# Causal attention and the dense feed-forward of layer 2: from two looped stages to one unrolled pipeline

**Profile.** One profiled execution on the slowest core, in us unless ns is written; L12 is line 12 of the kernel. 1 busy time (PEld: TensorE's weight loads), 2 busy tenths in 40 slices (PEclk: granted clock), 3 DMA queues, 4 the chain that ended last, 5 costly groups with the idle time before them and its releaser, 6 DMA issues. The chain is left out here.

```text
span 1678.0 us, 29853 instructions
## 1 busy us (share of the span) xinstructions
PE 1388.8 (83%) x8304; PEld 1223.2 (73%) x8305; DVE 896.0 (53%) x2317; ACT 630.0 (38%) x1320; POOL 550.5 (33%) x915
## 2 busy tenths in 40 slices
PE   1699999971299939999999982898888897499998
PEld 1699989861288828888888861787777786488887
DVE  3577677751345452222222223476757664488787
ACT  0355455530233343232323221344434443444443
POOL 1466677764400021111111105665646431000000
PEclk7799899985599969999999995599989999799999
DMA  3112222220663111111111113112212101312120
GB/s 85 49 54 78 62 63 62 61 62 19 251 213 100 63 38 48 50 50 50 45 49 50 51 45 95 41 55 58 60 58 60 43 26 45 107 46 70 48 66 26
DMA packets 115446, 109.20 MB, mean 65 GB/s; under 512 B 30512, under 2 KB 102765, under 8 KB 115341
## 3 DMA queue, kind: packets, MB, share of 16 engines
q1 hardware_dynamic: 103261, 77.40, 15.3%
q0 software_dynamic: 12080, 30.59, 5.9%
HBM read 68.66 MB, written 38.97 MB: 64 GB/s over the span
## 5 line engine op out<-in xcount | busy, mean ns | idle before, releaser
L1341 POOL DMA_INDIRECT expert_x<-xn_scratch,expert_ids x72 | 71.1, 988 | 450.5 <-DMA expert_ids<-table_scratch 204.5
L1393 PE MATMUL expert_y_ps<-expert_w,expert_gatedT 128*128 x576 | 136.3, 380 | 1.0 <-DVE expert_y L1461 1.0
L123 PE MATMUL expert_h_ps<-expert_w_hi,expert_xT 128*128 x288 | 120.7, 419 | 0.0
L2377 DVE SCALAR_TENSOR_TENSOR dense_acc<-dense_y_ps,kept_gates,dense_acc 128x256 f32<-128x256 f32 x256 | 106.0, 476 | 20.8 <-PE dense_y_ps L125 20.3
L1465 DVE TENSOR_TENSOR expert_xT<-expert_x_ps,expert_xT 128x256 fp32r<-128x256 f32 x72 | 30.6, 425 | 159.2 <-ACT expert_xT L1423 159.2
L125 PE MATMUL expert_h_ps<-expert_w_hi,expert_xT 128*128 x288 | 114.2, 396 | 0.0
L124 PE MATMUL expert_h_ps<-expert_w_lo,expert_xT 128*128 x288 | 114.1, 396 | 0.0
L1393 PEld LDWEIGHTS expert_y_ps<-expert_w,expert_gatedT 128*128 128x128 f32 x576 | 103.8, 190 | 12.5 <-issue 1.4
L1454 DVE TENSOR_TENSOR expert_gated<-expert_h_ps,expert_act_h 128x512 f32<-128x512 f32 x72 | 49.8, 692 | 115.6 <-PE expert_h_ps L125 115.6
L123 PE MATMUL shared_h_ps<-shared_xT,shared_w 128*128 128x512 f32 x128 | 51.0, 399 | 56.2 <-DVE shared_xT L1225 56.2
L559 POOL TENSOR_TENSOR cross_shifted<-cross_masked,cross_rowmax 128x1232 f32<-128x1232 f32 x32 | 72.1, 2252 | 57.5 <-DVE cross_rowmax L908 57.3
(11 more groups left out here) (299 smaller groups left out, 4335.7 us busy)
## 6 DMA issues: line engine op xcount, KB each, us to landing
y_scratch<-expert_y SPq DMA_DIRECT2D x72, 128.0 KB, 1.9
expert_w_lo<-in_L_ffn_ew POOLq DMA_DIRECT2D x16, 512.0 KB
cross_x<-in_x SPq DMA_DIRECT2D x32, 128.0 KB, 2.2
cross_x_again<-in_x SPq DMA_DIRECT2D x32, 128.0 KB, 2.1
x_scratch<-cross_x SPq DMA_DIRECT2D x32, 128.0 KB, 1.7
xn_scratch<-cross_xn SPq DMA_DIRECT2D x32, 128.0 KB, 2.8
xn1T_scratch<-cross_xn1T SPq DMA_DIRECT2D x32, 128.0 KB, 2.7
shared_xT<-xn1T_scratch SPq DMA_DIRECT2D x8, 512.0 KB, 3.9
```

Source lines behind the costliest of these rows:

```text
L123: pe.matmul(out, left[0], right[0], start=start, stop=False, skip_group_check=True)
L1341: pool.indirect_dma_start(out=x[:, i, :], out_offset=None, in_=k.xn[:, :], in_offset=bass.IndirectOffsetOnAxis(ap=ids[:, i:i + 1], axis=0) ...
L1393: mm = pe.matmul(y_ps[:, i, 0:D], gatedT[:, i, c * P:(c + 1) * P], w3[:, bass.ds(expert * (H0 // P * D) + c * D, D)], start=(c == 0), stop ...
L2377: ins = dve.scalar_tensor_tensor(out=acc[:, g, j, :], in0=y_ps[:, j, 0:D], scalar=k.gates[:, bass.ds(tile(t, j) * X + e, 1)], in1=so_far, ...
```

**Old kernel.**

| | before |
|---|---|
| timed runs, median (lowest to highest) | 1687.24 us (1682.97 to 1692.9) |
| span of the profiled execution | 1678.0 us |
| PE busy | 1388.8 us, 83% |
| PEld (weight loads) busy | 1223.2 us, 73% |
| DVE busy | 896.0 us, 53% |
| ACT busy | 630.0 us, 38% |
| POOL busy | 550.5 us, 33% |
| mean granted TensorE clock, share of full speed | 0.897 |

**Task.**

```python
normed = _rmsnorm(hidden_states, norm_w)
v_pool = jnp.concatenate([normed, memory_state], axis=1)
q = jnp.einsum('bsh,oh->bso', normed, q_w)
k = jnp.einsum('bth,oh->bto', v_pool, k_w)
logits = jnp.einsum('bsd,btd->bst', q, k) * scale
...
logits = jnp.where(mask[None], logits, -jnp.inf)
attn = jax.nn.softmax(logits, axis=-1)
h_tilde = jnp.einsum('bst,bth->bsh', attn, v_pool)
alpha = jax.nn.sigmoid(jnp.einsum('bsh,oh->bso', hidden_states, gate_w) + gate_b)
return (1.0 - alpha) * hidden_states + alpha * h_tilde
...
gate_full = jnp.einsum('bsk,bske->bse', topk_w, onehot)
h = jax.nn.gelu(jnp.einsum('bsd,edh->bseh', x, W1) + b1, approximate=False)
y = jnp.einsum('bseh,ehd->bsed', h, W2) + b2
expert_out = jnp.einsum('bse,bsed->bsd', gate_full, y)
shared = jax.nn.gelu(x @ Ws1 + bs1, approximate=False) @ Ws2 + bs2
return expert_out + shared
...
x = x + jnp.tanh(g_xattn[1]) * _L1_xattn_ref(_layernorm(x, axis=-1), ctx_1024, ...)
x = x + jnp.tanh(g_ffn[1]) * _L1_ffn_ref(_layernorm(x, axis=-1), L1_ffn_gate_W, ...)
```

**Change tried.** One function, `causal_and_dense`, takes the place of both. All steps are unrolled, with constant semaphore counts. A step moves 32 attention tiles by one lag and, from step 11 on, does five of 160 dense units; a unit is one of nine experts, or the bias, for a pair of tiles (256 tokens), with the hidden product of one unit beside the output product of the unit two before. The x3 of a pair stays in SBUF, and its turned form is split there. Query products are made for a pair of tiles, with 256 columns; context keys lie right behind a tile's own keys and share their chunks. Gates are turned, stored, and read back on all partitions; GpSimd multiplies them into the hidden activations, so that all experts add up in one PSUM bank and VectorE adds x3 once for a pair. The diff, cut to its core:

```diff
-    k.x3 = nc.dram_tensor("x3_scratch", (T, D), F32, kind="Internal").ap()
-    k.xn4T = nc.dram_tensor("xn4T_scratch", (D, T), F32, kind="Internal").ap()
+    k.gatesT = nc.dram_tensor("gatesT_scratch", (NT // 2, E, 2 * P), F32, kind="Internal").ap()
...
-        causal_attention(nc, a, k)
-        dense_experts(nc, a, k, out)
+        causal_and_dense(nc, a, k, out)
...
+        X = E + 1
+        PAIR = 2 * P
+        PAIRS = NT // 2
+        UNITS = X + 1
+        SLOTS = 5
+        DENSE = 11
...
+            def spread_gates(m):
+                sp.wait_ge(gatesT_ready, m + 1)
+                sp.dma_start(k.gatesT[m, :, :], gatesT[0:E, m % 2, :]).then_inc(gatesT_stored, 16)
+                sp.wait_ge(gatesT_stored, 16 * (m + 1))
+                if m == 0:
+                    sp.wait_ge(W_lo, 3)
+                if m >= 2:
+                    sp.wait_ge(gated_ready, E * (m - 1))
+                sp.dma_start(gates_all[:, m % 2 * (E * PAIR):(m % 2 + 1) * (E * PAIR)],
+                             k.gatesT[m, :, :].rearrange("e n -> (e n)").partition_broadcast(P)
+                             ).then_inc(gates_loaded[m % 2], 16)
...
+                if e == 0:
+                    pool.wait_ge(gates_loaded[m % 2], 16 * (m // 2 + 1))
+                pool.wait_ge(gelu_ready, hidden_count(g))
+                pool.tensor_tensor(act_h[:, i, :], act_h[:, i, :],
+                                   gates_all[:, (m % 2 * E + e) * PAIR:(m % 2 * E + e + 1) * PAIR], ALU.mult
+                                   ).then_inc(gated_ready, 1)
...
             def queries(t):
...
+                        mm = three_passes(pe, mm_ps[:, c * PAIR:(c + 1) * PAIR],
+                                          [part[:, kk, c * P:(c + 1) * P] for part in qk],
+                                          [part[:, side(t), kk, own(t):own(t) + PAIR] for part in keysT],
                                           start=(kk == 0 and c == 0), stop=(kk == KD - 1))
...
             def score(t):
...
+                n = (pos(t) + 1) * P + (EVEN if pos(t) < POS - 1 else 0)
+                q_parts = [[part[:, kk, query_cols(t)] for part in qT] for kk in range(KD)]
+                for at in range(0, n, BANK):
+                    end = min(at + BANK, n)
                     for kk in range(KD):
+                        mm = three_passes(pe, logits_ps[:, at:end], q_parts[kk],
+                                          [part[:, side(t), kk, own(t) + at:own(t) + end] for part in keysT],
+                                          start=(kk == 0), stop=(kk == KD - 1))
+                    if at == 0:
+                        mm = pe.matmul(logits_ps[:, 0:P], ident[:, :], above[:, :], start=False, stop=True,
+                                       skip_group_check=True)
...
+            def dense(st, j):
+                g = slot(st, j)
+                if g is None:
+                    return
+                if g < PAIRS * UNITS and g % UNITS < X:
+                    hidden(g)
+                if g >= 2:
+                    product(g - 2)
...
+            def hidden(g):
...
+                if n > 1:
+                    pe.wait_ge(gelu_ready, n - 1)
...
+                    mm = three_passes(pe, hid_ps[:, 0:PAIR], [part[:, e, kk, :] for part in W1],
+                                      [part[:, m % 3, kk, :] for part in xT],
+                                      start=(kk == 0), stop=(kk == KD - 1))
...
+                if u == 0 and m:
+                    pe.wait_ge(y_ready, m)
+                if u < X:
+                    n = hidden_count(g)
+                    pe.wait_ge(h_lo, n)
+                    for j in range(2):
+                        mm = three_passes(pe, y_ps[:, j * D:(j + 1) * D],
+                                          [part[:, (n - 1) % 2, j * P:(j + 1) * P] for part in h_parts],
+                                          [part[:, e, :] for part in W2],
+                                          start=(u == 0 and j == 0), stop=False)
...
+            def body(st):
...
+            def gelu(st, j):
...
+                    act.wait_ge(hid_done, n)
+                    if n > 2:
+                        act.wait_ge(h_lo, n - 2)
+                    act.activation(act_h[:, (n - 1) % 2, :], hid_ps[:, 0:PAIR], ACT.Gelu, bias=b1[:, e:e + 1]
+                                   ).then_inc(gelu_ready, 1)
+                if g is not None and g >= 1 and (g - 1) % UNITS < X and g - 1 < PAIRS * UNITS:
+                    g -= 1
+                    n = hidden_count(g)
+                    if g % UNITS:
+                        act.wait_ge(gated_ready, gated_count(g))
+                    else:
+                        act.wait_ge(gelu_ready, n)
+                    if n > 2:
+                        act.wait_ge(y_done, product_count(n - 2))
+                    act.activation(h_parts[0][:, (n - 1) % 2, :], act_h[:, (n - 1) % 2, :], ACT.Copy
+                                   ).then_inc(h_hi, 1)
...
+            def body(st):
+                t = tile(st, 2)
+                if t is not None:
+                    normalise(t)
+                t = tile(st, 5)
+                if t is not None:
+                    exponent(t)
+                t = tile(st, 8)
+                if t is not None and t % 2:
+                    exp_logits(t)
+                gelu(st, 0)
+                t = tile(st, 2)
+                if t is not None:
+                    turned_h_hi(t)
+                t = tile(st, 7)
+                if t is not None:
+                    normalise_x3(t)
+                gelu(st, 1)
+                t = tile(st, 3)
+                if t is not None:
+                    tanh(t)
...
```

More of the change, by code:

```diff
@@ L171, in freed, with __init__, take @@
         return self.last(name, t, lag)
+class Lease:
+    def __init__(self):
+        self.freed = None
+    def take(self, eng, sem, count):
+        if self.freed:
+            eng.wait_ge(*self.freed)
+        self.freed = (sem, count)
 class Named:
@@ L1473, in _ @@
             pipeline(dve, TILES, DEPTH, 4, lambda at: run(at, (11, copy_y), (8, gate), (6, x_lo)))
[L1476 to L1545, removed]
@@ L1548, in causal_attention @@
[L1548 to L1590, removed]
-        tanh_z = s.sb("tanh_z", [P, 4, D])
[L1592 to L1623, removed]
@@ L1679, in causal_attention @@
-        GROUPS = sum(groups(p) for p in range(POS))
-        def groups_before(t):
-            return t.round * GROUPS + sum(groups(p) for p in range(t.slot))
-        def half(t):
-            return t.round % 2
-        def keys_at(t, kk, start, n):
-            return bass.ds(half(t) * (KD * S) + (kk * S + start), n)
+        hid_ps = s.ps("hid_ps", [P, BANK])
+        y_ps = s.ps("y_ps", [P, BANK])
+        (qw_loaded, gate_loaded, ctxT_loaded, rest_loaded, dense_loaded) = s.sems(
+            "qw_loaded gate_loaded ctxT_loaded rest_loaded dense_loaded")
@@ new lines, in causal_and_dense, with pos, batch, side @@
+        gatesT_stored = s.sem("gatesT_stored")
+        gates_loaded = [s.sem(f"gates_loaded{i}") for i in range(2)]
+        y_stored = [s.sem(f"y_stored{i}") for i in range(2)]
+        LAST = 2 * (PAIRS - 1) + DENSE + 2
+        def pos(t):
+            return t % POS
+        def batch(t):
+            return t // POS
+        def side(t):
+            return batch(t) % 2
+        def groups(t):
+            return -(-(pos(t) + 2) // 4)
+        def groups_before(t):
+            return sum(groups(i) for i in range(t))
@@ L1691, in causal_attention, with tile, steps @@
+        def tile(st, lag):
+            t = st - lag
+            return t if 0 <= t < NT else None
+        def steps(body):
+            for st in range(LAST + 1):
+                body(st)
         block = s.block()
@@ L1712, in _ @@
-            pipeline(sp, NT, DEPTH, POS,
-                     lambda at: run(at, (1, load), (11, store_x3), (12, store_xn3T)))
-            for i in range(4):
-                sp.wait_ge(x3_stored[i], 16 * (NT // 4))
-                sp.wait_ge(xn3T_stored[i], 16 * (NT // 4))
+                if t >= 2:
+                    sp.wait_ge(part1_ready, t - 1)
+                sp.dma_start(x1[:, t % 2, :], k.x1s[t * P:(t + 1) * P, :]).then_inc(x1_loaded[t % 2], 16)
+            def spread_gates(m):
[9 more added lines that the diff above has]
+                             ).then_inc(gates_loaded[m % 2], 16)
@@ new lines, in body @@
+            def body(st):
+                t = tile(st, 0)
+                if t:
+                    load(t)
+                t = tile(st, 9)
+                if t is not None and t % 2:
+                    spread_gates(t // 2)
+                for j in range(SLOTS):
+                    g = slot(st, j)
+                    if g is not None and g >= UNITS and g % UNITS == 1:
+                        store(g // UNITS - 1)
+            steps(body)
+            for i in range(2):
+                sp.wait_ge(y_stored[i], 16 * (PAIRS // 2))
@@ L1789, in _ @@
```

(248 more changed lines are left out.)

1080 lines of the change are left out of this document (492 added, 588 removed).

**Estimate beforehand.** TensorE was taken to bound the changed stretch: 20 us preparation, 100 of attention alone, 26 shared steps of 17 and 55 of dense tail give 617 us where 678 were. Kernel forecast 1632 us, between 1575 and 1700.

**Outcome.** The kernel now needs 0.75% less time.

| | before | after |
|---|---|---|
| timed runs, median (lowest to highest) | 1690.37 us (1682.97 to 1701.35) | 1680.4 us (1668.83 to 1687.01) |
| span of the profiled execution | 1678.0 us | 1682.5 us |
| PE, DVE, ACT, POOL busy | 1388.8, 896.0, 630.0, 550.5 us | 1379.6, 826.5, 702.0, 601.7 us |

The ratio of after to before is 0.9925, with a 95% interval of 0.9901 to 0.995: faster by 0.75%, where 3.3% was forecast, with a range of 1575 to 1700 us. The two profiled executions are not of the median: the untouched stages end at 1001 us in the one before and at 1018 us in the one after, with a mean granted clock of 0.91 and 0.89 up to there. So the stretch that was changed is compared from those points on: 677 us before, 664.5 us after.

The account below looks back on a forecast made before the run.

Parts of the forecast that it names:

- TensorE is the limit, and the seam is worth removing: Changed stretch: TensorE busy 562 of the last 678 us; the seam between stages holds 15 us of TensorE work in 40.
- 20 us of preparation and 100 us of attention alone; 55 us of dense steps at the end: Unshared parts: 20 us preparation, 11 attention steps of about 9 us, 6 to 7 dense steps alone at the end.
- A shared step takes 17 us: 15 us of TensorE work, and some waiting: 26 shared steps: 7.7 us of attention plus ten blocks of six matmuls, 15 us; about 17 with in-order waits.
- the bad case: Shared steps: all four table loads fall between hidden products, 21 us a step, about 1730 us; chance of slower 0.18.
- About 500 us of TensorE work remain: Changed stretch: TensorE work left after savings on queries and context keys and 5 us more for hidden products.
- ScalarE's table loads are the new danger: ScalarE in shared steps: two to four loads, 2.6 to 5.1 us a step, beside nearly 10 us of other work.
- Wide queries save 58 us: Query products: 384 matmuls of 128 columns 0.21 us apart become 192 of 256 columns 0.12 us apart, 58 us less.
- Hidden products at half the width cost 5 us more: Dense units' hidden products: twice as many at half the width, taken as 5 us more TensorE work.

**Why the direction was right and the size was not.**

The main cause of the measured outcome is the depth of the new pipeline. The merged stage removes the seam between the two stages and half of the query matmuls, and gives most of it back in the 26 shared steps, in which attention and dense units run side by side. There the output product of a dense unit stands at the head of TensorE's queue and waits, 49 us in all, for the last link of the unit's chain across ScalarE, GpSimd, ScalarE and VectorE, which the two slots between hidden and output product do not cover; and behind waits of TensorE the granted clock falls to 0.5, for 34 us in all. With the output product three slots behind its hidden product instead of two, one buffer more for it, and nothing else changed, the kernel took 1599.4 us, ratio 0.9505, against 1680.4 us and 0.9925 for the change as it was made: 4.2 points, or 71 us of 1690 (each ratio is to the kernel before as measured beside it). The stretch that was changed took 677 us before, 664.5 us after, and 594.5 us with the third slot: 70 of 82.5 us had been given back.

Point by point, with the stretch from the end of the untouched stages on, 677 us before, forecast 617, measured 664.5 us (the forecast holds a slip of a few us: 617 is 61 us less than 678, not 58, and 1632 is 55 less than 1687):

- *TensorE is the limit, and the seam is worth removing.* Right. TensorE was busy 414 of the 473 us of the shared steps. The seam, 45 us with 14 us of TensorE work, is gone.
- *20 us of preparation and 100 us of attention alone; 55 us of dense steps at the end.* Nearly right one by one: 18, 110 and 63.5 us. Together they came out 16.5 us above the forecast, of the 47.5 us by which the stretch was missed.
- *A shared step takes 17 us: 15 us of TensorE work, and some waiting.* This is the term that failed: 18.2 us a step, 473 us against 442, which is 31 of the 47.5 us. TensorE was busy for 15.9 us of a step and idle for 2.3. The prediction added up the work of each engine and put 2 us of waiting on top as a lump; it did not follow one unit through the engines in their fixed orders, and it took the 15 us as a time that waits do not change. The chain was named only for the bad case, with the wrong cause. With a third slot a step took 405 / 26 = 15.6 us, with 14.8 us of TensorE work at a granted clock of 1.00: the 15 us of work could be had, but not with two slots.
- *About 500 us of TensorE work remain.* It was 538 us, and 509 with the third slot. That the second comes near is in part luck: the queries saved less than was forecast and the dense products cost more, as said below, while savings that the sum had no term for made up for it. Counted in the traces from each matmul's start to the next one's (or to its own end, where a wait follows), the transposes of the attention take 40 us where 62 were, in part because 10 us of them instead of 22 fall into stretches with a granted clock of 0.5.
- *ScalarE's table loads are the new danger.* Wrong. The count was within the stated two to four (56 loads, two a step; Tanh needs none), but with Tanh in Gelu's place, and so without those loads, the kernel took 1669.38 us, ratio 0.9893, about 0.3% better than with them, with intervals that overlap; with a third slot as well it gained nothing over the third slot alone (0.9529 against 0.9505). Half of the loads stand ahead of Exp, behind which ScalarE waits 66 us for row maxima anyway; the others did not lengthen TensorE's wait, which was 53.3 us without loads and 54.4 us with them. The Trainium skill, "ScalarE: Activation LUTs", section "What ACT_TABLE_LOAD costs", gives 1283 ns for a load and about 1380 ns more for a drain; the trace agrees on the load (1283 ns), and shows no drain: one load runs from 1310.18 to 1311.46 us, ScalarE's instruction before it ends at 1310.16, and the next activation starts at 1311.47.
- *The gates now cost a link.* The prediction did not price it. A multiplication of 128 x 256 takes 0.74 us on GpSimd, but it also stands behind GpSimd's other work: for one unit whose output product TensorE waited for, it began 3.6 us after its Gelu had ended. Of these, though, ScalarE's next step for the unit lost only 0.33 us to the gate, since it stands behind the next unit's Gelu in ScalarE's own queue; over the shared steps that step waited 28 us for the gate. With the multiplication left out, and two slots as they were, the kernel took 1645.01 us, ratio 0.9696: 2.3 of the 4.2 points. Before the change the gate was a multiply-add on VectorE behind the output product, and TensorE was busy for 60 of 60 us in the steady dense stretch.
- *Wide queries save 58 us.* Mis-sized by a factor of two: with 128-column queries put back the kernel took 1697.68 us, ratio 1.0075, so they save about 25 us. The rows for 128 columns were read in a stretch with a granted clock of 0.5 (1.2 GHz), those for 256 columns at 1.0 (2.4 GHz); at full clock both start 0.11 to 0.12 us apart, so between these two widths only the number of matmuls counts.
- *Hidden products at half the width cost 5 us more.* Too low, but how much of it is the width stays open. Counted from start to start as above, the hidden products take 103 us before, 130 us after and 119 us with the third slot, 16 to 27 us more. The output products, whose number and width the change left alone, rise too: from 104 us to 117, and 110 with the third slot. So a part is the price of short blocks between other work, which the prediction did not have: where TensorE changes from a transpose to a hidden product at 1319.70 us, the first matmul starts 0.21 us ahead of the second, not 0.12.
- *Slower, about 1730 us, if the loads fall on the chain.* It did not come about: without any loads the kernel was hardly faster. A chain did hold TensorE up, but by other links.

What stays open is how the 29 us of busy time that the third slot saved divide: by the estimate from the 34 us at a granted clock of 0.5, some 17 us are clock, and of the other 12 about 4 us are blocks that start anew after a wait, but no run parts them. Nor does a run part the links of the chain that remain without the gate.

**What to carry to other kernels.**

When stages are merged into one unrolled pipeline, write down one unit's way through all engines, with the work that stands ahead of it in each queue, and give it slots and buffers until the consumer at the limiting engine hardly waits; here one slot and one buffer more were worth 71 us, more than the merge itself. Work moved to an idle engine is not free if it becomes a link of that chain. And before two rows are compared for price, look up the granted clock of both stretches.

**What the runs showed of the hardware.**

- fp32r matmuls of 128 and of 256 columns start the same time apart, 0.11 and 0.12 us at a granted clock of 1.0; at 0.5 a query of 128 columns takes 0.21 us.
- 56 function table loads, 72 us of ScalarE's time, cost the kernel about 5 us, with intervals that overlap: the shared steps took 472 us without them and 473 us with them, and with a third slot 405 us either way. A Tanh between two Gelus needed no load: none of the 56 stands ahead of Tanh.
- With the 49 us of one wait removed, and some new waits in its place, TensorE's idle time in the shared steps fell by 39 us, but the steps became 68 us shorter: its busy time fell by 29 us as well, at a granted clock of 1.00 instead of 0.96. Each of the nine stretches at 0.5, 34 us in all, had begun at the end of a wait of TensorE of 0.9 to 2.2 us or within 2 us behind it; 20 other waits of that length were followed by none.
